# Two tuned Newton steps for POOL's roots, turns and counting one place later, pair weights made before the count is read

### What does this kernel compute?

```python
# end of the graph network (out: weighted sum over incoming edges), per node
h = layer_norm(elu(out) + h, ln_w[1], ln_b[1])
x = x + layer_norm(h, on_w, on_b)
xt = layernorm(x)                                  # each divides by sqrt(var + 1e-5)
# choice of experts
scores = softmax(xt @ gate_w + gate_b)             # 16 experts
s = scores + bias
# 4 best of 8 groups of two by their sum, then the 4 best experts in them
idx = top_k(s_masked, 4)
w = scores[idx] * 2.5
y = sum over the 4 of  w * ((silu(xt @ Wu + bu) * (xt @ Wg + bg)) @ Wd + bd)
y = y + (silu(xt @ sWu + sbu) * (xt @ sWg + sbg)) @ sWd + sbd      # shared expert
out = x + y
```

### Which lines change?

The starting constant of the root and the constants of its Newton steps are replaced, and two steps are made in place of three. PE transposes tiles 1 to 8 behind the piece of their half round and not ahead of it, and ACT copies them out at the start of the next half round; ACT squares ahead of normalising. PE counts at piece 22 in place of 21. DVE makes the pair weights `pw` ahead of the wait for the count, keeps the four masks `taken`, and its stretches are cut at other places.

```diff
--- before.py
+++ after.py
@@ -1537,6 +1537,7 @@
 LEAD = 4
 FRONT = 2 * (NT + 2 - LEAD) + 1
 ROUNDS = NT + 2
+NEWTON = ((0.703952253, 0.703952253 * 2.38924456), (0.5, 1.5))
 
 
 class Head:
@@ -1688,11 +1689,11 @@
             pool.wait_ge(self.squares_made, sum(min(max(s + 1 - i, 0), NT) for i in range(3)))
             v, r, t = self.ssq[:, s, :], self.r[:, s, :], self.t[:, s, :]
             step(pool.tensor_scalar(v, v, 1.0 / DM, LN_EPS, ALU.mult, ALU.add))
-            step(pool.tensor_scalar(r.bitcast(I32), v.bitcast(I32), -0.5, float(0x5F3759DF), ALU.mult, ALU.add))
-            for _ in range(3):
+            step(pool.tensor_scalar(r.bitcast(I32), v.bitcast(I32), -0.5, float(0x5F1FFFF9), ALU.mult, ALU.add))
+            for slope, level in NEWTON:
                 step(pool.tensor_tensor(t, r, r, ALU.mult))
                 step(pool.tensor_tensor(t, t, v, ALU.mult))
-                step(pool.tensor_scalar(t, t, -0.5, 1.5, ALU.mult, ALU.add))
+                step(pool.tensor_scalar(t, t, -slope, level, ALU.mult, ALU.add))
                 step(pool.tensor_tensor(r, r, t, ALU.mult))
             if s >= 2:
                 step(pool.tensor_tensor(self.shift[:, s - 2:s - 1], self.r[:, s, 2:3], self.less[:, 2, s - 2:s - 1],
@@ -1728,11 +1729,13 @@
             last.then_inc(self.logits_made, 1)
 
         def half(s, second):
-            if second and 0 <= s - 3 < NT:
+            if second and s - 3 in (0, NT - 1):
                 turn(s - 3)
 
         def half_behind(s, second):
-            if second and s - 3 == NT - 1:
+            if second and 0 < s - 3 < NT - 1:
+                turn(s - 3)
+            elif second and s - 3 == NT - 1:
                 logits(s - 3)
             elif not second and 0 <= s - 4 < NT - 1:
                 logits(s - 4)
@@ -1838,14 +1841,16 @@
 
         def half(s, second):
             if not second:
+                if 0 < s - 4 < NT - 1:
+                    take_x(s - 4)
                 if 0 <= s + 1 < NT:
                     low(s + 1)
+                if 0 <= s < NT:
+                    square(s, 0)
                 if 0 <= s - 3 < NT:
                     normalise(s - 3)
-                if 0 <= s < NT:
-                    square(s, 0)
                 return
-            if 0 <= s - 3 < NT:
+            if s - 3 in (0, NT - 1):
                 take_x(s - 3)
             if 0 <= s - 2 < NT:
                 square(s - 2, 2)
@@ -2080,14 +2085,23 @@
             step(dve.tensor_tensor(dst_[:, :, n:NE], src_[:, :, n:NE], src_[:, :, 0:NE - n], ALU.add))
             src_, n = dst_, 2 * n
         run, nt, nti, zer, cum, base, te = self.run, self.nt, self.nti, self.zer, self.cum, self.base, self.te
+        pk, pw, place, lane, lanef, tilef, tokv = (
+            self.pk, self.pw, self.place, self.lane, self.lanef, self.tilef, self.tokv)
+        taken = [self.above[:, q * NT * NE:(q + 1) * NT * NE].rearrange("p (t e) -> p t e", e=NE) for q in range(TOPE)]
+        for q in range(TOPE):
+            step(dve.scalar_tensor_tensor(out=taken[q], in0=c2[:, :, :], scalar=float(q + 1), in1=sel[:, :, :],
+                                          op0=ALU.is_equal, op1=ALU.mult))
+            step(dve.tensor_tensor(s[:, :, :], taken[q], sc[:, :, :], ALU.mult))
+            step(dve.tensor_reduce(pw[:, q, :], s[:, :, :], AX.X, ALU.add))
+        step(dve.tensor_scalar(pw[:, :, :], pw[:, :, :], SCALE, None, ALU.mult))
         step(dve.memset(run[:, :], 0.0))
+        yield
         dve.wait_ge(self.counted, 1)
         step(dve.tensor_copy(pos[:, :, :], self.psC[0].rearrange("p (t e) -> p t e", e=NE)))
         step(dve.tensor_copy(tot[:, :, :], self.psC[1].rearrange("p (t e) -> p t e", e=NE)))
         for t in range(NT):
             step(dve.tensor_tensor(pos[:, t, :], pos[:, t, :], run[:, :], ALU.add))
             step(dve.tensor_tensor(run[:, :], run[:, :], tot[:, t, :], ALU.add))
-        yield
         step(dve.tensor_scalar(nti[:, :], run[:, :], float(P - 1), None, ALU.add))
         step(dve.tensor_scalar(nti[:, :], nti[:, :], P.bit_length() - 1, None, ALU.arith_shift_right))
         step(dve.tensor_copy(nt[:, :], nti[:, :]))
@@ -2097,18 +2111,10 @@
         step(dve.tensor_scalar(base[:, :], base[:, :], float(P), None, ALU.mult))
         step(dve.tensor_tensor(pos[:, :, :], pos[:, :, :],
                                base[:, :].rearrange("p (a e) -> p a e", a=1).broadcast_to([P, NT, NE]), ALU.add))
-        pk, pw, place, lane, lanef, tilef, tokv = (
-            self.pk, self.pw, self.place, self.lane, self.lanef, self.tilef, self.tokv)
+        yield
         for q in range(TOPE):
-            step(dve.scalar_tensor_tensor(out=c1[:, :, :], in0=c2[:, :, :], scalar=float(q + 1), in1=sel[:, :, :],
-                                          op0=ALU.is_equal, op1=ALU.mult))
-            step(dve.tensor_tensor(s[:, :, :], c1[:, :, :], pos[:, :, :], ALU.mult))
+            step(dve.tensor_tensor(s[:, :, :], taken[q], pos[:, :, :], ALU.mult))
             step(dve.tensor_reduce(pk[:, q, :], s[:, :, :], AX.X, ALU.add))
-            step(dve.tensor_tensor(s[:, :, :], c1[:, :, :], sc[:, :, :], ALU.mult))
-            step(dve.tensor_reduce(pw[:, q, :], s[:, :, :], AX.X, ALU.add))
-            if q == 1:
-                yield
-        step(dve.tensor_scalar(pw[:, :, :], pw[:, :, :], SCALE, None, ALU.mult))
         step(dve.tensor_copy(place[:, :, :], pk[:, :, :]))
         step(dve.tensor_scalar(lane[:, :, :], place[:, :, :], P - 1, None, ALU.bitwise_and))
         step(dve.tensor_copy(lanef[:, :, :], lane[:, :, :]))
@@ -2200,7 +2206,7 @@
 
 
 SCORES_AT = FRONT + 1
-COUNT_AT = FRONT + 4
+COUNT_AT = FRONT + 5
 PAIRS_AT = tuple(FRONT + 11 + j for j in range(NT // 2))
 
 
```

### Where does the old version spend its time?

One profiled execution on the slowest core, in us unless ns is written; L12 is line 12 of the kernel. 1 busy time (PEld: TensorE's weight loads), 2 busy tenths in 40 slices (PEclk: granted clock), 3 DMA queues, 4 the chain that ended last, 5 costly groups with the idle time before them and its releaser, 6 DMA issues. The chain is left out here.

```text
span 2813.9 us, 49560 instructions
## 1 busy us (share of the span) xinstructions
PE 2434.8 (87%) x8580; PEld 1347.9 (48%) x8581; DVE 1821.8 (65%) x7091; ACT 1266.9 (45%) x4233; POOL 999.8 (36%) x1321
## 2 busy tenths in 40 slices
PE   4997999849991898999948995797799999999995
PEld 2554555425550464555524553454455555555552
DVE  4887999969998565999977997758322222222221
ACT  1006999938885002999937886640000000000000
POOL 0104666447771002666627774320011211121110
PEclk9999999969996899999968998898899999999998
DMA  4006888638982103888848895210652462244223
GB/s 151 21 29 213 267 265 264 215 112 305 306 299 96 34 23 114 265 265 261 266 144 288 305 303 184 68 61 30 231 156 45 128 210 48 45 128 133 45 45 77
DMA packets 136852, 453.28 MB, mean 161 GB/s; under 512 B 19825, under 2 KB 43794, under 8 KB 136702
## 3 DMA queue, kind: packets, MB, share of 16 engines
q0 software_dynamic: 69664, 328.90, 37.6%
q1 hardware_dynamic: 67122, 123.66, 13.6%
HBM read 418.18 MB, written 38.30 MB: 162 GB/s over the span
## 5 line engine op out<-in xcount | busy, mean ns | idle before, releaser
L949 POOL DMA_INDIRECT lg_hse<-hs_table,src_columns x368 | 354.0, 962 | 446.3 <-POOLq L806 302.8
L1047 PE MATMUL lg_ps<-hd_parts,lg_ohT 128*128 x2208 | 438.7, 329 | 49.7 <-ACT lg_ohT L1095 26.7
L1147 DVE CUSTOM_DVE_ANT_0 lg_tt<-lg_tt,lg_arow 128x96 f32<-128x96 f32 x2208 | 409.1, 247 | 0.0
L1047 PEld LDWEIGHTS lg_ps<-hd_parts,lg_ohT 128*128 128x128 bf16 x2208 | 209.2, 97 | 308.5 <-issue 188.6
L2453 ACT ACTIVATE h<-h 128x512 f32<-128x512 f32 x46 | 28.9, 629 | 705.1 <-DVE h L2488 705.1
L1051 PE MATMUL lg_ps<-lg_hse,ident 128*128 128x388 f32 x736 | 300.9, 490 | 0.0
L2374 PE MATMUL routed_psG<-expert_weights,h 128*128 x552 | 249.9, 603 | 11.3 <-issue 11.3
L1312 PE MATMUL ag_ps<-ag_msg,ag_oh 128*128 128x388 f32 x736 | 243.3, 494 | 12.1 <-ACT ag_msg L1327 11.8
L1312 PE MATMUL ag_ps<-expert_weights 128*128 128x388 f32 x736 | 242.9, 493 | 12.2 <-ACT expert_weights L1327 12.0
L2409 PE MATMUL routed_psY<-expert_weights,h 128*128 x736 | 246.6, 488 | 2.5 <-DVE h L2502 2.5
L2374 PE MATMUL routed_psU<-expert_weights,h 128*128 x552 | 244.5, 592 | 0.0
(11 more groups left out here) (404 smaller groups left out, 3979.3 us busy)
## 6 DMA issues: line engine op xcount, KB each, us to landing
lg_dstrow<-sorted_dst SPq DMA_DIRECT2D x184, 128.0 KB, 4.9
expert_weights<-in_L_ffn_Wu_dram SPq DMA_DIRECT2D x9, 1536.0 KB
expert_weights<-in_L_ffn_Wg_dram SPq DMA_DIRECT2D x9, 1536.0 KB
expert_weights<-in_L_ffn_Wd_dram SPq DMA_DIRECT2D x9, 1536.0 KB
hs_table<-proj_row SPq DMA_DIRECT2D x20, 388.0 KB, 2.3
lg_hse<-hs_table,src_columns POOLq DMA_INDIRECT x368, 5.1
Wd<-in_L_gnn_Wdst_dram SPq DMA_DIRECT2D x2, 2304.0 KB, 8.8
Ws<-in_L_gnn_Wsrc_dram SPq DMA_DIRECT2D x2, 2304.0 KB, 14.2
```

The lines of the kernel that those rows point to most:

```text
L949: self.pool.indirect_dma_start(self.hse[:, k, j, :], None, self.K.hs_tab, bass.IndirectOffsetOnAxis(ap=self.K.srccol[:, 2 * n + j:2 * n + ...
L1047: last = pe.matmul(ps[q][j][:, a, 0:HW], ohT[:, k % ONEHOT_SLOTS, j * P:(j + 1) * P], K.hdp[:, bass.ds(b, 1), part_, a * HW:(a + 1) * HW], ...
L1147: last = dve.tensor_tensor_reduce(out=t4[:, x // HH, cols], in0=t4[:, x // HH, cols], in1=arow[:, x // HH % 2, cols], scale=1.0, scalar=0. ...
```

### How long did it take before?

| | |
|---|---|
| median of 3 runs (lowest to highest) | 2814.49 us (2814.32 to 2815.26) |
| profiled execution | 2815.58 us, its span 2813.9 us |
| granted PE clock, mean | 0.942 of full speed |
| PE busy | 2434.8 us (87%) |
| DVE busy | 1821.8 us (65%) |
| ACT busy | 1266.9 us (45%) |
| POOL busy | 999.8 us (36%) |
| head, about | 1733 to 2002 us from the start of the span |

### What was predicted before the run?

The limit was taken to pass from POOL's root loop starving PE, to PE, then to DVE. Terms -5.5 - 4 - 1 - 1.7 = -12 us, less 1 us for new waits, gave 2803.5 us, range 2799.5 to 2809.

### Did it help?

Change in run time: -0.31%.

The changed kernel takes 2805.93 us (median of 7 runs, 2803.67 to 2808.59), the kernel before 2814.32 us (7 runs, 2813.22 to 2815.26). The ratio is 0.9969 with a 95% interval of 0.9959 to 0.9979: 8.4 us, or 0.3%, faster. 2803.5 us had been forecast, with a range of 2799.5 to 2809 us.

What follows compares the result with a forecast made beforehand.

Steps and rivals of the forecast that it cites:

- five rounds, 5.5 us: Head, ahead of PE's third turn: each of five rounds loses one Newton step, so that turn comes about 5.5 us earlier.
- the hole of 5.68 us: PE's idle time ahead of the third turn; a gate product of 6.04 us fills it, net about -4 us.
- the second tile's logits: Head, on PE: these logits now follow their turn at once, which costs PE some 1.5 us.
- the small waits ahead of later turns, 1.7 us: Head, on PE: waits ahead of later turns, 1.7 us together, mostly go; counted as -1 us.
- DVE's idle 1.75 us: DVE's only idle time up to 1975 us, filled by weights made ahead of the count; worth -1.7 us.
- the moved product's 5 us: An up product moved into PE's 9.60 us hole; DVE sets the pace, so PE's other 3 us are taken back.
- the routed stage moves as a whole: Behind the head: the routed stage starts when the pairs are there and moves as a whole.
- The rival: Routed stage: denser PE work lowers its clock from 0.97 to 0.95, costing 16 us, 2819 us; slower by over 0.2%: 0.04.
- new waits: Head: ScalarE waits anew on a later turn; 1 us taken off the gain.

### Why the size was nearly right, and which step failed

**The main cause.** PE does the same work, but starts the stretch in which it is always busy sooner, because it waits less for the front of the head (the normalisations of ten tiles, which PE then transposes, each in a "turn"). The head is measured from DVE's first row in it to the first turn of the routed stage. From its start PE's first gate product of the shared expert comes 3.4 us earlier, because three rounds of POOL's roots stand ahead of it and each has lost a Newton step of 1.1 us. The way from there to the second gate product shrinks by 4.3 us (23.82 to 19.54 us), because that product no longer stands behind the third turn, for which PE had idled 5.68 us. From the count of the chosen experts to the routed stage 1.3 us are won (79.05 to 77.75 us), and 0.25 us between. That is 9.2 us of head. The profiled spans differ by 9.7 us; the other 0.5 us is a head that started 0.9 us earlier and a routed stage 0.5 us longer, with no code changed in either. The medians differ by 8.4 us.

**That a Newton step is 1.12 us and lies on the path ahead of the third turn, in five rounds, 5.5 us: right in the step's size, wrong in the count of rounds.** This is the step that failed. With the new root alone the second gate product came 3.9 us earlier, with the new root added to the rest of the change 3.3 us (from 56.79 to 53.52 us behind the head's start), and the head then fell by 3.0 us, from 262.73 to 259.71 us. Only the three rounds ahead of the first gate product count in full: each is one step shorter, 3.3 us together. With one step in place of two, the first gate product came another 3.1 us earlier, and the way between the two products stayed at 19.5 us; the head fell to 255.95 us, where five rounds would have given 254.2 us.

The fourth round was lost for a reason that the kernel before already shows. In DVE's order the bias of the first gate product, which waits for PE, stands ahead of the next normalisation, and there the bias and the root of the fourth round were done at nearly the same time:

```profile
1778.43 0.69 DVE L1970 TENSOR_TENSOR pen<-head_psG,expert_weights 128x512 f32<-128x512 f32 x1 [2.91 <-PE head_psG L1742]
1778.78 0.19 POOL L1698 TENSOR_TENSOR head_shift<-head_r,head_less 128x1 f32<-128x1 f32 x1
1779.06 1.02 DVE L1936 SCALAR_TENSOR_TENSOR h<-h,head_less,expert_weights 128x768 f32<-128x768 f32 x1
```

So the forecast took PE to hang on the rounds, and not the rounds on PE. With the new root alone the fourth root was ready 1.0 us ahead of that bias and the normalisation began 1.6 us behind the root. The fifth round's root did get 0.9 us shorter there (6.3 to 5.35 us), but the first gate product was 0.45 us longer. In the whole change the third turn waits for nothing, with three Newton steps as with two, so both rounds are hidden.

The forecast also added up two parts that overlap. The new root alone and the moved turns alone came to 10.3 us of head, and beside the turns the root gave 1.9 us less than alone. Of that, 0.6 us lies ahead of the second gate product; 1.3 us lies behind it, where each part by itself takes away the same small waits of PE.

**That the moved turn fills the hole of 5.68 us and is worth 4 us net: right.** Between the two gate products 4.2 us were gained with the turns alone and 4.3 us with the whole change. With ACT's squares put back in their old order nothing moved (53.58 against 53.52 us), so it is not the squares; PE's order and ACT's copies, which must follow it, were not parted. The cost inside was undersized: 1.5 us had been set for the second tile's logits, and PE waits 2.69 us ahead of them. ACT's copy of the turn stands behind a SiLU, which needs a table first:

```profile
1781.78 1.28 ACT L1884 ACT_TABLE_LOAD   x1
1783.08 0.63 ACT L1884 ACTIVATE pen<-pen 128x512 f32<-128x512 f32 x1
1783.61 0.79 ACT L1879 ACTIVATE expert_weights<-head_psX 128x768 f32<-128x768 f32 x1
```

The Trainium skill, "ScalarE: Activation LUTs", section "What ACT_TABLE_LOAD costs", gives about 1283 ns for such a load; the row here, 1.28 us, agrees. The same section adds some 1380 ns of draining to each switch of tables; that does not show here, as the SiLU began 0.02 us behind the load.

**That the small waits ahead of later turns, 1.7 us, mostly go: the waits went, the gain did not come.** PE waits for none of the later turns, but from the second gate product to the count it takes 128.44 us, against 128.69 us before. The second gate product runs 7.09 us in place of 6.04 us, and the third turn now lies in this stretch and not ahead of it (0.7 us). The longer product goes with a lower granted clock, as the busy times by stretch show (before, then after; stretches from the first gate product on, columns as in the row of the routed stage):

```profile
1770.61:1780.61 10.00, 9.50 (x28) 5.11 (x29) 6.92 (x13) 5.04 (x8) 4.15 (x15) 0.76 0.37 119
1780.61:1794.43 13.82, 8.13 (x34) 5.17 (x33) 10.31 (x19) 10.09 (x15) 5.14 (x15) 0.81 0.20 58
1794.43:1813.01 18.58, 18.58 (x64) 10.24 (x64) 13.03 (x25) 11.46 (x17) 4.85 (x15) 0.96 0.26 70
```

```profile
1766.28:1775.72 9.44, 9.44 (x24) 4.72 (x25) 5.83 (x12) 5.53 (x9) 3.35 (x11) 0.69 0.38 126
1775.72:1785.82 10.10, 7.41 (x32) 4.26 (x32) 9.03 (x17) 6.07 (x9) 3.52 (x6) 1.00 0.26 79
1785.82:1806.15 20.33, 20.33 (x71) 11.29 (x70) 15.64 (x28) 14.00 (x22) 4.74 (x16) 0.92 0.23 67
```

The stretch that begins with the second gate product runs at 0.92 in place of 0.96. That the new order brings this is not shown: the product took 6.04, 6.35 and 6.74 us in the three kernels with the old order, and 6.75 to 7.09 us in the five with the new one.

**That counting one piece later is worth only DVE's idle 1.75 us, and not the moved product's 5 us: right.** With this part alone the head fell by 1.7 us: 2.5 us less from the count on, and 0.8 us of scatter the other way ahead of it. PE's wait for DVE behind the tables rose from 2.78 to 5.13 us. The idle time of 1.75 us in DVE's row is gone in the kernel after. In all eight kernels the way from the count to the routed stage is 78.3 to 79.4 us with the old place of the count and 76.6 to 78.1 us with the new one, 1.4 us apart in the mean. But 1.75 us was not DVE's only idle time up to 1975 us, as the forecast had it: DVE also waited 3.45 us there for the up product behind the pairs. That wait was 2.78 us with the count alone and 3.75 us in the whole change, which is most of the difference between 2.5 and 1.3 us.

```profile
1974.63 0.69 DVE L1975 TENSOR_TENSOR pen<-head_psU,expert_weights 128x512 f32<-128x512 f32 x1 [3.45 <-PE head_psU L1742]
```

**That the routed stage moves as a whole: right.** It has 770.2 us of PE work before and 770.4 us after, at a clock of 0.97 in both. The rival, a lower clock there and 2819 us, did not come.

**The sum.** 11 us were forecast and 9.2 us measured in the head. Too much had been counted for the two later rounds (2.1 us), for the wait ahead of the second tile's logits (1.2 us too little taken off) and for the count (0.4 us), and nothing for the two gate products, which were 0.6 and 1.05 us longer. Against that stood 1 us taken off for new waits, a wait of 0.50 us ahead of the second turn that went as well, the small waits, all 1.7 us of them gone where 1 us had been counted, and a third turn that takes PE 0.7 us in its new place and had taken 1.3 us. Together these come within 0.7 us of what was measured. So the median came within 2.5 us of the forecast because errors of both signs met; that closeness is luck, and the direction and the three causes of gain are not.

What stays open is why the unchanged stages ahead of and behind the head scatter by 3 to 4 us from one execution to the next, and what sets the length of the first two gate products. Neither was tried. The interval of the ratio leaves the gain of 8.4 us uncertain by about 3 us, and the marks inside the head, with a scatter of up to 0.8 us, are the better measure.

### What carries over to other kernels?

Two gains on the same waits don't add up; here they overlapped by 1.9 us of 10.3. Before summing, redraw the order of the engine with the first change made, and ask whether the second still ends a wait there. A dependent chain that fills a pipeline counted here in full only for the rounds ahead of the first product; after that, look at what the consumers' queues put ahead of it. Small gains in a long kernel are read from marks inside the stage, against a kernel with the same code up to the mark, and not from the whole time.

### What did the hardware show beside?

POOL's operations on three elements take 0.19 to 0.20 us, but up to 0.92 us while DVE works on two tensors in SBUF. POOL and then DVE in the kernel after:

```profile
1782.91 0.78 POOL L1694 TENSOR_TENSOR head_t<-head_r 128x3 f32<-128x3 f32 x1
1783.78 0.92 POOL L1695 TENSOR_TENSOR head_t<-head_t,head_ssq 128x3 f32<-128x3 f32 x1
1784.78 0.73 POOL L1696 TENSOR_SCALAR head_t<-head_t 128x3 f32<-128x3 f32 x1
1785.59 0.19 POOL L1697 TENSOR_TENSOR head_r<-head_r,head_t 128x3 f32<-128x3 f32 x1
```

```profile
1782.70 0.95 DVE L1931 SCALAR_TENSOR_TENSOR expert_weights<-expert_weights 128x768 f32<-128x768 f32 x1
1783.68 0.96 DVE L1934 SCALAR_TENSOR_TENSOR h<-expert_weights,h 128x768 f32<-128x768 f32 x1
1784.57 0.08 DVE L1934 DVE_READ_ACCUMULATOR h<-expert_weights,h 128x1 f32 x1
1784.68 0.15 DVE L1918 TENSOR_SCALAR head_less<-head_total 128x1 f32<-128x1 f32 x1
1784.76 0.69 DVE L1988 TENSOR_TENSOR pen<-pen 128x512 f32<-128x512 f32 x1
```

Each long row of POOL ends within 0.1 us of the end of a DVE operation (L1931 at 1783.65, L1934 at 1784.64, L1988 at 1785.45 us). The Trainium skill, "SBUF — State Buffer", section "SBUF: two separate sides", states that a DVE operation with two SBUF inputs and a GpSimd operation that reads SBUF exclude each other for a whole instruction; these rows agree. So the root of the fifth round took 5.3 us here with two steps, from 1781.85 to 1787.15 us, against 4.2 us for the round before it, which met less of DVE's work. No run took this contention away by itself.

The first gate product, behind an idle PE of 31 to 38 us and one turn, took from 7.78 to 8.42 us in eight kernels, against 5.3 us at full clock. The granted clock of the turn ahead of it was 0.50, the lower level of 1.2 GHz, both before and after the change. Of two kernels with the same code up to there one took 7.78 us and the other 8.37 us, so single rows of that product compare no closer than 0.6 us.
